# Paired output steps in a scan layer, and another order for the first and the last token tiles

## What was changed

The two steps of a pair now share their places: both convolutions stand at the pair's beginning, the Toeplitz blocks ahead of each step's large groups, and the outputs of both steps at the pair's end, first the two parts with the states and then the two with `tsb`. Both halves of the states stand together ahead of the last large group of step 7. VectorE's order in the layers stays as it was.

At the start the first weight slab waits for the second token tile, the statistics of tile 4 stand behind the normalisation of tiles 2 and 3, whose reciprocal deviations are made one by one, and the parameters and what is computed from them come later. At the end the last tile is computed in pieces of 512, 256 and 256 columns; bias times gate plus `x` is made for it before its matmuls end, and its stores go out by piece, those of the last piece on two queues.

```diff
@@ -70,9 +70,14 @@
     return {(st, k): keys[2 * st + k] for st in range(8) for k in range(2)}
 
 
+def pieces(q):
+
+    return ((0, 512), (512, 512)) if q + 1 < NQ else ((0, 512), (512, 256), (768, 256))
+
+
 def units(st):
 
-    return ((0,), (1,), (2,), (3, 4), (5,), (6,), (7,), ())[st]
+    return (st, st + 1) if st % 2 == 0 else ()
 
 
 def gated_rest(nb):
...
@@ -394,7 +404,7 @@
             return no[key + (1,)]
 
         def rstd_no(q):
-            return q // 2 + 1 if q < 8 else q // 4 + 3
+            return (1, 1, 2, 3, 4, 4, 5, 5)[q] if q < 8 else q // 4 + 4
 
         def next_toep(i, st):
             return (i, st + 1) if st < 7 else (i + 1, 0)
@@ -425,10 +435,10 @@
             for q in range(4):
                 load_x(q)
             e.dma_start(out=pbf[:], in_=pbf_dr[:, :]).then_inc(pbf_in, 16)
-            for q in range(4, 8):
+            for q in range(4, 10):
                 load_x(q)
             e.dma_start(out=parm[:], in_=parm_dr[:, :]).then_inc(parm_in, 16)
-            for q in range(8, NQ):
+            for q in range(10, NQ):
                 load_x(q)
             e.wait_ge(e_out, 64)
             load_e(0)
@@ -541,8 +551,11 @@
                     load_xo(q + NXO)
                 if q % 4 == 3 and q // 4 + 3 < NP:
                     load_xgc(q // 4 + 3)
+            e.wait_ge(ex_done, 2 * NQ + 1)
+            for r in range(2, 4):
+                store_last(e, 2, r)
             for k in range(NXO):
-                e.wait_ge(y_out[k], 64 * len(range(k, NQ, NXO)))
+                e.wait_ge(y_out[k], 64 * len(range(k, NQ, NXO)) + (128 if k == (NQ - 1) % NXO else 0))
 
         def gpsimd_program(e):
             def load_slab(w):
@@ -563,6 +576,7 @@
                 e.dma_start(out=wd[:, :].rearrange("p (h k c) -> p k h c", h=2, k=NH)[:, k],
                             in_=wdt[k].rearrange("p (h c) -> p h c", h=2)).then_inc(wd_in, 16)
 
+            e.wait_ge(x_in[1], 16)
             load_slab(0)
             e.wait_ge(x_in[3], 16)
             for w in range(1, 30):
@@ -687,29 +701,32 @@
                                        u_of(i)[:, lo:lo + 64], start=True, stop=True)
                 ins.then_inc(ring_done, 1)
 
-            def outputs(i, st):
-                ps = bank_free(("y", i, st))
-                if st == 0:
-                    e.wait_ge(scan_done, 2 * i + 2)
-                    if i == 0:
-                        e.wait_ge(zero_done, 5)
-                e.wait_ge(tev_done, 8 * i + st + 1)
-                for s4 in range(4):
-                    g, q = 2 * st + s4 // 2, s4 % 2
-                    for j in range(4):
-                        rows = slice(32 * j, 32 * j + 32)
-                        v0 = 256 * g + 128 * q
-                        h0 = 1028 * (i % 2) + 64 * g + 32 * q
-                        e.matmul(ps[rows, 128 * s4:128 * (s4 + 1)], h_sb[rows, h0:h0 + 32],
-                                 vm[rows, v0:v0 + 128], start=(s4 == 0), stop=False, skip_group_check=True)
-                for s4 in range(4):
-                    for j in range(4):
-                        rows = slice(32 * j, 32 * j + 32)
-                        lo = NC * (32 * j + 4 * st + s4)
-                        t0 = 2048 * (st % 2) + 512 * j + 128 * s4
-                        ins = e.matmul(ps[rows, 128 * s4:128 * (s4 + 1)], u_of(i)[:, lo:lo + NC],
-                                       tsb[:, t0:t0 + 128], start=False, stop=True, skip_group_check=True)
-                ins.then_inc(ring_done, 1)
+            def outputs(i, first, second):
+                ps = {}
+                for st in (first, second):
+                    ps[st] = bank_free(("y", i, st))
+                    if st == 0:
+                        e.wait_ge(scan_done, 2 * i + 2)
+                        if i == 0:
+                            e.wait_ge(zero_done, 5)
+                    for s4 in range(4):
+                        g, q = 2 * st + s4 // 2, s4 % 2
+                        for j in range(4):
+                            rows = slice(32 * j, 32 * j + 32)
+                            v0 = 256 * g + 128 * q
+                            h0 = 1028 * (i % 2) + 64 * g + 32 * q
+                            e.matmul(ps[st][rows, 128 * s4:128 * (s4 + 1)], h_sb[rows, h0:h0 + 32],
+                                     vm[rows, v0:v0 + 128], start=(s4 == 0), stop=False, skip_group_check=True)
+                for st in (first, second):
+                    e.wait_ge(tev_done, 8 * i + st + 1)
+                    for s4 in range(4):
+                        for j in range(4):
+                            rows = slice(32 * j, 32 * j + 32)
+                            lo = NC * (32 * j + 4 * st + s4)
+                            t0 = 2048 * (st % 2) + 512 * j + 128 * s4
+                            ins = e.matmul(ps[st][rows, 128 * s4:128 * (s4 + 1)], u_of(i)[:, lo:lo + NC],
+                                           tsb[:, t0:t0 + 128], start=False, stop=True, skip_group_check=True)
+                    ins.then_inc(ring_done, 1)
 
             def xn_transpose(q):
                 ps = bank_free(("xn", q)).bitcast(BF16)
@@ -764,23 +781,28 @@
                 more = i + 1 < NI
                 for st in range(8):
                     for k in range(2):
-                        if more and k < len(units(st)):
-                            conv(i + 1, units(st)[k])
-                        if more and st == 7:
-                            states(i + 1, k)
-                        if more and k == 1 and st < 7:
+                        if more and k == 0:
+                            for unit in units(st):
+                                conv(i + 1, unit)
+                        if k == 0 and st % 2 == 0 and i + st > 0:
+                            toeplitz(i, st)
+                        if more and k == 1 and units(st):
                             u_transpose(i + 1, units(st)[0])
                         if more and k == 1 and st in (5, 6):
                             w_transpose(i + 1, st - 5)
+                        if more and k == 1 and st == 7:
+                            states(i + 1, 0)
+                            states(i + 1, 1)
                         if at[st, k][0] in ("x1", "x2"):
                             in_proj(at[st, k])
                         else:
                             gated(at[st, k])
-                    if more and len(units(st)) == 2:
+                    if more and units(st):
                         u_transpose(i + 1, units(st)[1])
-                    if more or st < 7:
-                        toeplitz(*next_toep(i, st))
-                    outputs(i, st)
+                    if st % 2 == 0:
+                        toeplitz(i, st + 1)
+                    else:
+                        outputs(i, st - 1, st)
 
             for nb in range(1, NB):
                 for mh in gated_rest(nb):
@@ -799,13 +821,17 @@
                 s, r = divmod(q, 4)
                 if r == 0:
                     e.wait_ge(xgc_in[s % 3], 32 * (s // 3 + 1))
-                for half in range(2):
-                    ps = bank_free(("e", q, half))
+                for c, (lo, n) in enumerate(pieces(q)):
+                    ps = bank_free(("e", q, c))
                     for k in range(NI):
-                        ins = e.matmul(ps, xgc(s, k)[:, 128 * r:128 * (r + 1)],
-                                       wout(k)[:, 512 * half:512 * (half + 1)],
-                                       start=(k == 0), stop=(k == NI - 1))
+                        ins = e.matmul(ps[:, 0:n], xgc(s, k)[:, 128 * r:128 * (r + 1)],
+                                       wout(k)[:, lo:lo + n], start=(k == 0), stop=(k == NI - 1))
                     ins.then_inc(gemm_done, 1)
+
+        def store_last(e, c, r):
+            lo, n = pieces(NQ - 1)[c]
+            e.dma_start(out=out_rows[4 * (NQ - 1) + r][:, lo:lo + n],
+                        in_=xo_of(NQ - 1)[32 * r:32 * r + 32, lo:lo + n]).then_inc(y_out[(NQ - 1) % NXO], 16)
 
         def scalar_program(e):
             def take(key):
@@ -901,23 +927,24 @@
             e.wait_ge(pack_in, 16)
             e.activation(lnv[:, NQ:NQ + 1], cns[:, 0:1], AF.Ln)
             rstd(0, 2)
-            rstd(2, 2)
+            rstd(2, 1)
             xn_evac(0)
+            rstd(3, 1)
             xn_evac(1)
-            rstd(4, 2)
             xn_evac(2)
             xn_evac(3)
+            rstd(4, 2)
             rstd(6, 2)
-            e.wait_ge(parm_in, 16)
-            e.activation(tmp1[:], par["al1"], AF.Exp).then_inc(exp_done, 1)
-            e.activation(ed1[:], par["ld1"], AF.Exp).then_inc(exp_done, 1)
             for mh in range(2):
                 gate_evac(("gate", 0, mh, 0))
             for q in range(4, 8):
                 xn_evac(q)
-            rstd(8, 4)
             for mh in range(2):
                 gate_evac(("gate", 0, mh, 1))
+            rstd(8, 4)
+            e.wait_ge(parm_in, 16)
```

(99 more changed lines are left out.)

## The program it belongs to

```python
xn = _layernorm(x, axis=-1)                       # x: 16 x 2048 x 1024, f32
xp = xn @ in_proj_w.T + in_proj_b                 # 1024 -> 2 * 2048
x1, x2 = jnp.split(xp, 2, axis=-1)
u = silu(causal depthwise convolution of x1, 4 taps, + conv_b)
def step(h, u_t):                                 # 2048 channels x 16 states
    h = dA * h + dB * u_t[..., None]
    y = jnp.einsum('bdn,dn->bd', h, C_param)
    return (h, y)
_, ys = jax.lax.scan(step, h0, u over time)
s = (ys * silu(x2)) @ out_proj_w.T + out_proj_b
g = silu((silu(xn @ wg.T) * (xn @ wu.T)) @ wd.T)  # hidden width 3072, int32 weights / 127
x = x + s * g
```

## The kernel as it stood

| | before |
|---|---|
| median of 3 runs | 1970.7 us (1968.29 to 1972.58) |
| profiled execution's own time | 1969.71 us |
| its span, slowest core (of 1956.4 to 1968.2) | 1968.2 us |
| PE busy | 1916.8 us, 97% of the span |
| DVE busy | 910.1 us, 46% |
| ACT busy | 655.8 us, 33% |
| share of PE on the chain that ended last | 89% |

### Profiler output for the unedited kernel

One profiled execution on the slowest core, in us unless ns is written; L12 is line 12 of the kernel. 1 busy time (PEld: TensorE's weight loads), 2 busy tenths in 40 slices (PEclk: granted clock), 3 DMA queues, 4 the chain that ended last, 5 costly groups with the idle time before them and its releaser, 6 DMA issues.

```text
span 1968.2 us, 40607 instructions; the slowest of 8 cores (1956.4 to 1968.2 us)
## 1 busy us (share of the span) xinstructions
PE 1916.8 (97%) x15360; PEld 897.9 (46%) x15360; DVE 910.1 (46%) x819; ACT 655.8 (33%) x1003; POOL 163.4 (8%) x292
## 2 busy tenths in 40 slices
PE   5999999999999999999999999999999999999998
PEld 2544444444444444444444444444444444444443
DVE  6852002678887788887863210122101221035665
ACT  4651223556666566665531211211111111100000
POOL 1113100000000000000002310122000110000000
PEclk9999999999999999999999999999999999999999
DMA  8989634666677667667639940577603555058994
GB/s 223 226 160 154 109 86 117 129 153 172 160 179 178 163 156 170 165 161 167 144 60 148 150 72 25 110 113 109 114 25 59 76 76 105 29 167 242 268 273 109
DMA packets 142393, 270.60 MB, mean 137 GB/s; under 512 B 20352, under 2 KB 75904, under 8 KB 140160
## 3 DMA queue, kind: packets, MB, share of 16 engines
q1 hardware_dynamic: 78656, 164.17, 31.8%
q0 software_dynamic: 47616, 75.52, 26.6%
q10 hardware_dynamic: 15936, 28.32, 4.1%
HBM read 281.46 MB, written 61.96 MB: 174 GB/s over the span
## 4 chain that ended last, share of the span: by engine, by line
PE 89%; SPq 5%; DMA 4%; issue 1%; DVE 1%; ACT 0%; DVEq 0%; ACTq 0%; POOLq 0%
PE ps_b L628 33%; PE ps_b L617 19%; PE ps_b L725 16%; PE ps_b L805 11%; DMA x1r<-x_dr 3%; SPq L443 2%; SPq L453 2%; PE ps_t L644 2%; PE ps_b L710 2%; PE ps_b L703 2%; PE ps_b L657 1%; PE ps_b L666 1%; DMA wsl<-wgr 1%; PE ps_b L674 1%; SPq L482 1%
## 5 line engine op out<-in xcount | busy, mean ns | idle before, releaser
L628 PE MATMUL ps_b<-xnt,wsl 128*128 128x512 bf16 x3072 | 671.6, 380 | 7.3 <-ACT xnt L879 5.6
L617 PE MATMUL ps_b<-xnt,wsl 128*128 128x512 bf16 x2048 | 482.6, 380 | 4.0 <-issue 2.2
L628 PEld LDWEIGHTS ps_b<-xnt,wsl 128*128 128x128 bf16 x3072 | 299.3, 98 | 367.8 <-issue 14.0
L1073 DVE SCALAR_TENSOR_TENSOR hid<-ps_b,pack_sb,gat 128x512 bf16<-128x512 f32 x182 | 136.6, 751 | 608.9 <-PE ps_b L628 604.3
L1036 DVE TENSOR_TENSOR tsb<-ps_t,pbf_sb 128x2048 bf16<-128x2048 f32 x128 | 292.7, 2287 | 131.6 <-PE ps_t L644 131.5
L725 PE MATMUL ps_b<-wd,hid 128*128 128x512 bf16 x1456 | 318.7, 379 | 2.4 <-DVE hid L1073 2.4
L617 PEld LDWEIGHTS ps_b<-xnt,wsl 128*128 128x128 bf16 x2048 | 186.0, 98 | 217.9 <-issue 30.4
L840 ACT ACTIVATE gat<-ps_b,pack_sb 128x512 bf16<-128x512 f32 x192 | 131.4, 687 | 458.7 <-PE ps_b L628 457.7
L725 PEld LDWEIGHTS ps_b<-wd,hid 128*128 128x128 bf16 x1456 | 141.7, 98 | 174.5 <-issue 5.1
L805 PE MATMUL ps_b<-xnt 128*128 128x512 bf16 x768 | 166.2, 379 | 0.0
L895 ACT ACTIVATE gst<-ps_b,pack_sb 128x512 bf16<-128x512 f32 x64 | 44.0, 687 | 295.8 <-PE ps_b L725 295.8
(11 more groups left out here) (63 smaller groups left out, 1088.3 us busy)
## 6 DMA issues: line engine op xcount, KB each, us to landing
x1r<-x_dr SPq DMA_DIRECT2D x512, 128.6 KB, 5.7
wsl<-wgr POOLq DMA_DIRECT2D x96, 256.0 KB, 4.3
wsl<-wur POOLq DMA_DIRECT2D x96, 256.0 KB, 4.2
x_dr<-x1h SPq DMA_DIRECT2D x128, 128.8 KB
xin<-x SPq DMA_DIRECT2D x32, 512.0 KB, 10.4
xg_dr<-yt SPq DMA_DIRECT2D x16, 1024.0 KB, 14.0
wd<-wdt POOLq DMA_DIRECT2D x48, 256.0 KB, 6.6
xnt<-xg_dr SPq DMA_DIRECT2D x12, 1024.0 KB, 13.2
```

Source lines behind the costliest of these rows:

```text
L617: ins = e.matmul(ps, w[:, 128 * k:128 * (k + 1)], xnt[:, TOK * k + 512 * p:TOK * k + 512 * (p + 1)], start=(k == 0), stop=(k == NK - 1))
L628: ins = e.matmul(ps, w[:, 128 * k:128 * (k + 1)], xnt[:, lo:lo + 512], start=(k == 0), stop=(k == NK - 1))
L1073: e.scalar_tensor_tensor(hid_of(nb, mh)[:, 512 * p:512 * (p + 1)], bank(key), cns[:, 2:3], gat[:, lo:lo + 512], ALU.mult, ALU.mult).then_i ...
```

## On the chip

Change in run time: +0.4%.

The kernel became slower, not faster: the ratio of its time to that of the kernel before is 1.004, with a 95% interval of 1.0025 to 1.0054. The medians of 21 runs each are 1979.24 and 1971.35 us. Some runs of both kernels lie far above (up to 2298 us) and are left out of the ratio.

A forecast was written before the change was run, and what follows sets the result against it. The prediction took TensorE to bound the kernel in the scan layers. 16 us from fewer changes of tile shape and about 2 us each at start and end sum to 20 us, giving 1951 us, range 1943 to 1961 us.

The forecast's parts named there:

- the 16 us counted for changes of tile shape: Scan layers, TensorE: 158 fewer changes of tile shape at 0.10 us each, 16 us saved, all on TensorE's path.
- I reckon that it just fits: Scan layers, VectorE: its 4.43 us transposition between two evacuations that paired Toeplitz groups wait for takes nothing back.
- Its way to a slower kernel: Scan layers: each of 64 pairs waits 0.5 us for VectorE, 32 us in all, giving 1983 us; chance of slower 0.05.
- The new order at the start: Start: statistics leave the way of tiles 2 and 3, first weight slab not beside first tiles; about 2 us saved.
- the last tile in pieces at the end: End: two short operations instead of three long ones, half the stores on each of two queues; about 2 us saved.

## Review

### Why the prediction was wrong

The forecast was 1951 us, 20 us faster; the kernel became 0.4% slower, and the measured 1979 us lies above the range of 1943 to 1961 us. Of the 28 us between them some 9.5 us are a loss that the forecast put at nothing, a wait behind VectorE; with that wait removed the kernel is still only level with the kernel before (ratio 0.9992), although start and end bring 4 us: the 16 us counted for changes of tile shape didn't reach the time.

**The main cause of the slower time.** In layers 13 to 15 some of the large matmul groups belong to the gated part, and VectorE, not ScalarE, takes their `up` products out of PSUM. With four banks going round, the paired order gives the pair's second convolution the bank of the last large group before the outputs. Where that is an `up` product, the convolution waits until VectorE comes to it, and VectorE did a 4.43 us transposition or a gating first: about 1.0, 2.9 to 3.6, 0.8 and 1.9 us, 6.6 to 7.3 us in all on every core. Behind the longest pause TensorE's granted clock was 0.57 in the mean of 4 us on the fastest core, and eight matmuls that take 1.89 us took 3.32 us; every core had 3.4 to 10.2 us at half clock (1.2 GHz) in layer 14, 3.4 us of it on four cores by a wait for a transfer. Layer 14 went from 43.8 to 50.4 us in the mean of the cores. With nothing changed but VectorE's order in these layers (the `up` product before the transposition and the gating) the time was 1966.2 us and the ratio to the kernel before 0.9992 in place of 1.0040, which is 9.5 us, and seven of eight cores had no half clock in layer 14. With the paired order in these three layers alone, and start and end as changed, the time was 1972.65 us, 7.2 us more than with start and end alone.

**The step that failed: "I reckon that it just fits".** The prediction saw that VectorE works in order and that its 4.43 us transposition would stand in the way, and put the cost at nothing. It looked at the Toeplitz evacuations alone, and there it was right: TensorE waited 0.4 us in all for one, 1.6 us before the change. It didn't go through the list of banks to ask who frees the one that each group takes, and so not the layers whose groups VectorE frees. Its way to a slower kernel had the engine and the operation, but the wrong waiter: 0.5 us in each of 64 pairs, where four waits in three layers did it. That its 1983 us lies near the measured 1979 us is chance.

**The term that was mis-sized: 16 us for 158 changes of tile shape, 0.10 us each.** With the paired order in all layers and VectorE's order mended the ratio was 0.9992; with the order of before in all layers, and the same start and end, it was 0.9980. So of the 16 us nothing clear of noise reached the time. (The mended order costs two waits of its own, 1.1 and 1.5 us.) The price was right at the place where it was read: a second group of the same shape adds 0.19 to 0.23 us, where a group that brings another shape takes 0.33 or 0.34 us. The Trainium skill ("TensorEngine Tiling (Array Packing)", Key Properties) says that a change of the tiling mode drains TensorE; the trace agrees, with about 0.10 us for a change. But the quickest tenth of layers 1 to 12 went from 42.3 to 41.6 us only, 0.7 us and not the 1.0 us of ten changes, and a wait that wasn't in the sum is large enough for the rest: the projection behind a pair's first Toeplitz group needs a bank from which ScalarE has just read one of the outputs that now come two at a time. It starts 0.42 to 0.45 us after the Toeplitz group in the median, against 0.33 us elsewhere; 0.1 us in each of 48 pairs are 5 us a core. And few layers are undisturbed. In the three kernels traced with the paired order there, layers 1 to 12 took 509.1, 512.9 and 508.2 us in the mean of the cores, in the three with the order of before 513.6, 512.9 and 514.0 us, some 3 us more. On the slowest core nothing is left of that (517.0 us before, 517.8 us with the full change), and the slowest sets the time. With the paired order in layers 0 to 12 alone, and the start and end as changed, the time was 1966.6 us, with start and end alone 1965.4 us, the same within the noise.

By the traces, what took the gain there is pauses and the half clock. The sums for layers 1 to 12, in the mean of the cores, in us (pauses of TensorE of more than 0.35 us):

| | paired order there (full change; layers 0 to 12 only; VectorE's order mended) | order of before there (kernel before; start and end only; layers 13 to 15 paired) |
|---|---|---|
| waits for the convolutions' transfers | 1.4; 3.3; 1.3 | 0.6; 0.0; 0.4 |
| pauses without a releaser that the profile shows | 3.9; 4.6; 3.2 | 2.9; 2.7; 3.3 |
| time at half clock | 3.0; 5.6; 3.0 | 0.9; 0.0; 1.7 |

The waits for transfers and the half clock are larger in each of the three traces with the paired order than in any of the others; the pauses without a releaser don't separate the two. That the two convolutions side by side are the reason why the transfers come late is argued from where the waits stand; no run took this apart.

**What was right.** The new order at the start and the last tile in pieces at the end were put at 2 us each. Alone they gave 1965.4 us against 1969.7 us, ratio 0.998, and the time from the last matmul to the end fell from 6.6 to 4.5 us.

**The spread of the cores** was no term of the sum. Over the runs counted the mean of all cores' spans was 1960.9 us before and 1964.8 us after, 3.9 us apart, while the slowest core's went from 1966.5 to 1976.7 us, 10.2 us (two series of runs, which differ by about 2 us in the kernel before; by the ratio the time rose 7.9 us). The slowest core is another one from run to run. In the profiled execution of the changed kernel it was the one with the most time at half clock in layers 1 to 12, 10.2 us, where four of the eight cores had none.

### What to carry to other kernels

Before the order of groups on a shared ring of PSUM banks is changed, write down for each group whose bank it takes over and which engine frees it, also in the layers at either end, where the groups are of another kind; then look what that engine does first. A saving on TensorE counts on the core that pauses most: look at the spans of all cores and their clocks, not at the fastest layer. Where a wait appears behind an engine that works in order, try that engine's order first: two lines took back some 9.5 us here. And a price that is right for one group isn't yet a gain in the time: of 16 us counted over the scan layers nothing was left on the slowest core.

### What the runs showed of the hardware

A pause can cost more than itself. On core 4 of the changed kernel TensorE paused 2.18 us between two matmuls of one group of outputs in layer 11; the windows view (length, PE busy, granted clock, DMA share, GB/s):

```profile
850.00:853.40 3.40, 3.10 (x94) 1.00 0.92 211
853.40:855.60 2.20, 0.07 (x8) 1.00 0.26 84
855.60:859.00 3.40, 2.97 (x62) 0.68 0.24 59
859.00:862.00 3.00, 3.00 (x15) 0.79 0.51 122
862.00:870.00 8.00, 7.70 (x117) 1.00 0.44 83
```

The clock falls to 1.2 GHz only 1.2 us after this pause, while the engine is at work again, and is back at 2.4 GHz from 862 us on. In layer 14 it fell on core 0 while the engine still stood, 1.6 us before the pause of 3.63 us ended. In the changed kernel's scan layers each of the 19 stretches at half clock stands by a pause of 1.5 to 3.6 us, but not every such pause brought one: after pauses of 2.61 us (core 0) and 2.33 us (core 7) the clock stayed up. The Trainium skill ("TensorE: Matmul & The Clock Gate", HAM oscillation) describes kernels whose TensorE falls back to the lower clock when it waits for data. The trace agrees that the lower clock follows a wait; here it followed single pauses, and neither was a wait for a transfer: 2.18 us in this place, where the profile names no releaser, and 3.60 us in layer 14, where a PSUM bank wasn't free.

That pause waited for nothing that the profile names ("issue"). In the six traces there are 116 such pauses of over 0.6 us in the scan layers, and each of them ended 1.0 to 1.9 us after a packet of 16,384 bytes of the instruction queue had landed. A core gets 86 such packets in the scan layers, one in 9.4 us, so that a pause at random would stand so close behind one in some 10 of 100 cases (an estimate from these numbers). That TensorE waits there for its instructions is argued from this; no run tested it. The paired order didn't make these pauses more frequent (19 on eight cores before and after). The Trainium skill ("Runtime: NRT & Kernel Launch", Instruction fetch mechanics) says that instructions come in 16 KiB blocks over a queue of the engine's own and that the step from one to the next is mostly hidden. The size of the block agrees; by this reading the step isn't always hidden, with the longest of these pauses in the changed kernel at 3.4 us.
